# A graph network's first layer with its source blocks laid out by whole tiles: 67 tiles of edges for 70

### Which function is being tuned?

```python
q = (z @ Wq + bq).reshape(L, H, D)      # L = 512 nodes, H = 8 heads, D = 64
k = (z @ Wk + bk).reshape(L, H, D)
v = (z @ Wv + bv).reshape(L, H, D)
scores = jnp.einsum('ehd,ehd->eh', q[row], k[col]) * scale + bias
m = jax.ops.segment_max(scores, row, num_segments=L)
p = jnp.exp(scores - m[row])
ssum = jax.ops.segment_sum(p, row, num_segments=L)
alpha = p / ssum[row]
out = jax.ops.segment_sum(alpha[:, :, None] * v[col], row, num_segments=L)
return out.reshape(L, C) @ Wo + bo
```

### Which lines change?

A block now begins at a whole tile and no longer at an even one, so `ST` is 67. The block's number is kept for each tile and not for each pair: 67 entries, 12 in a word, in six words. TensorE looks the block up for every tile in all four loops that use it, and loads the words again ahead of three of them. The groups of gathers are 14, 14, 14, 14 and 11 tiles.

```diff
-ST = ET + 2 * NT - 2
-PAIRS = ST // 2
+ST = ET + NT - 1
+PER_WORD = 12
+WORDS = -(-ST // PER_WORD)
...
-    GROUPS = [range(lo, lo + 14) for lo in range(0, ST, 14)]
+    GROUPS = [range(lo, min(lo + 14, ST)) for lo in range(0, ST, 14)]
...
-        words = [pe.value_load(st["words"][0:1, k:k + 1]) for k in range(4)]
-
-        def block_of(pair):
-            return (words[pair // 9] >> (2 * (pair % 9))) & 3
+        def load_words():
+            return [pe.value_load(st["words"][0:1, k:k + 1]) for k in range(WORDS)]
+
+        def block_of(words, t):
+            return (words[t // PER_WORD] >> (2 * (t % PER_WORD))) & 3
+
+        words = load_words()
...
-            if t % 2 == 0:
-                counts = ps[:, bass.ds(block_of(t // 2), 1), :].rearrange("p o c -> p (o c)")
+            counts = ps[:, bass.ds(block_of(words, t), 1), :].rearrange("p o c -> p (o c)")
...
+        words = load_words()
         for g, tiles in enumerate(GROUPS):
...
-                if t % 2 == 0:
-                    sums = sum_psum[:, bass.ds(block_of(t // 2), 1), :].rearrange("p o c -> p (o c)")
+                sums = sum_psum[:, bass.ds(block_of(words, t), 1), :].rearrange("p o c -> p (o c)")
...
+        words = load_words()
         pe.wait_ge(sem["blo"], 1)
         for g, tiles in enumerate(bound_tiles):
             for t in tiles:
-                if t % 2 == 0:
-                    bounds = bound_hl[:, bass.ds(block_of(t // 2), 1)].rearrange("p o k h -> p (o k h)")
+                bounds = bound_hl[:, bass.ds(block_of(words, t), 1)].rearrange("p o k h -> p (o k h)")
...
+        words = load_words()
         for t in range(ST):
-            if t % 2 == 0:
-                of = block_of(t // 2)
-                out = ps[:, bass.ds(of + 4, 1), :].rearrange("p o c -> p (o c)")
-                den = ps[:, 3, bass.ds(of * H0, H0)]
+            of = block_of(words, t)
+            out = ps[:, bass.ds(of + 4, 1), :].rearrange("p o c -> p (o c)")
+            den = ps[:, 3, bass.ds(of * H0, H0)]
...
-    for k in range(9):
+    for k in range(PER_WORD):
         pool.memset(o.place[:, :, k:k + 1], float(4 ** k)).then_inc(o.sem["place"], 1)
...
-    dve.tensor_scalar(o.total[:], ps[:, 7, 2 * P:2 * P + NT], float(2 * P - 1), None, ALU.add).then_inc(s["total"], 1)
+    dve.tensor_scalar(o.total[:], ps[:, 7, 2 * P:2 * P + NT], float(P - 1), None, ALU.add).then_inc(s["total"], 1)
...
-    dve.tensor_scalar(o.pad[:], o.total[:], 8, 8, ALU.logical_shift_right, ALU.logical_shift_left).then_inc(s["pad"], 1)
+    dve.tensor_scalar(o.pad[:], o.total[:], 7, 7, ALU.logical_shift_right, ALU.logical_shift_left).then_inc(s["pad"], 1)
...
-    dve.tensor_scalar(tile_node[:].rearrange("p (t k) -> p t k", k=2),
-                      block[:, 0:PAIRS].unsqueeze(2).to_broadcast([P, PAIRS, 2]), float(P), None, ALU.mult)
-    dve.wait_ge(s["place"], 9)
+    dve.tensor_scalar(tile_node[:], block[:, 0:ST], float(P), None, ALU.mult)
+    dve.wait_ge(s["place"], PER_WORD)
```

More of the change, by code:

```diff
@@ L519, in _ @@
             if t % 5 == 0:
-                own = slice(t, t + 5)
-                dve.tensor_tensor(local[:, own, :], cx.iota_h[:, 0:P].unsqueeze(1).to_broadcast([P, 5, P]),
-                                  src_local[:, own].unsqueeze(2).to_broadcast([P, 5, P]), ALU.is_equal
+                own = slice(t, min(t + 5, ST))
+                n = own.stop - own.start
+                dve.tensor_tensor(local[:, own, :], cx.iota_h[:, 0:P].unsqueeze(1).to_broadcast([P, n, P]),
+                                  src_local[:, own].unsqueeze(2).to_broadcast([P, n, P]), ALU.is_equal
                                   ).then_inc(sem["local"], 1)
@@ L531, in guard_arguments @@
             own = slice(GROUPS[g][0], GROUPS[g][-1] + 1)
+            n = len(GROUPS[g])
             dve.wait_ge(s_sg[g], 16 * len(GROUPS[g]))
@@ L534, in guard_arguments @@
             dve.wait_ge(sem["s"], g + 1)
-            dve.tensor_tensor(diff[:, own], s[:, own], top[:].unsqueeze(1).to_broadcast([P, 14, H0]), ALU.subtract
+            dve.tensor_tensor(diff[:, own], s[:, own], top[:].unsqueeze(1).to_broadcast([P, n, H0]), ALU.subtract
                               ).then_inc(sem["diff"], 1)
@@ L540, in guard_arguments @@
             for m in range(M):
-                dve.tensor_scalar(arg[:, g % 2, m], diff[:, own], m * GUARD_STEP, GUARD_STEP, ALU.add, ALU.min
+                dve.tensor_scalar(arg[:, g % 2, m, 0:n], diff[:, own], m * GUARD_STEP, GUARD_STEP, ALU.add, ALU.min
                                   ).then_inc(sem["arg"], 1)
@@ L620, in exponentials @@
             act.wait_ge(sem["arg"], M * (g + 1))
-            act.activation(w[:, g % 2].rearrange("p t m h -> p m t h"), arg[:, g % 2], ACT.Exp, scale=1.0 / GUARD_T
+            n = len(GROUPS[g])
+            act.activation(w[:, g % 2, 0:n].rearrange("p t m h -> p m t h"), arg[:, g % 2, :, 0:n], ACT.Exp, scale=1.0 / GUARD_T
                            ).then_inc(sem["w"], 1)
@@ L908, in __init__ @@
         self.ones = cx.sb(tag + "_ones", [P, P], BF16, stack)
[L909 to L912, removed]
+        self.first_i = cx.sb(tag + "_first_i", [P, WORDS * PER_WORD], I32, stack)
+        self.first = cx.sb(tag + "_first", [P, WORDS * PER_WORD], F32, stack)
+        self.place = cx.sb(tag + "_place", [P, WORDS, PER_WORD], F32, stack)
+        self.packed = cx.sb(tag + "_packed", [P, 2, WORDS * PER_WORD], F32, stack)
         self.blk = cx.sb(tag + "_blk", [P, ET], I32, stack)
@@ L923, in __init__ @@
         self.skip = cx.sb(tag + "_skip", [P, ET], F32, stack)
-        self.tile_f = cx.sb(tag + "_tile_f", [P, 3, 36], F32, stack)
+        self.tile_f = cx.sb(tag + "_tile_f", [P, 3, WORDS * PER_WORD], F32, stack)
         names = ("fill", "half", "tri", "iota", "consts", "blk", "mask", "count", "per_tile", "rank", "total", "pad", "base",
@@ L932, in order_pool @@
     pool.memset(o.tri_f[:], 1.0).then_inc(o.sem["fill"], 1)
-    pool.iota(o.first_i[:], pattern=[[1, 36]], base=0, channel_multiplier=0).then_inc(o.sem["iota"], 1)
+    pool.iota(o.first_i[:], pattern=[[1, WORDS * PER_WORD]], base=0, channel_multiplier=0).then_inc(o.sem["iota"], 1)
     pool.wait_ge(o.sem["fill"], 1)
@@ L1007, in order_tiles @@
     s = o.sem
-    dve.tensor_scalar(o.tile_f[:, 0, :], o.first[:], float(2 * P), o.base[:, 1:2], ALU.mult, ALU.is_ge
+    dve.tensor_scalar(o.tile_f[:, 0, :], o.first[:], float(P), o.base[:, 1:2], ALU.mult, ALU.is_ge
                       ).then_inc(s["tile"], 1)
@@ L1011, in order_tiles @@
         dve.wait_ge(s["tile"], b - 1)
-        dve.tensor_scalar(o.tile_f[:, 2, :], o.first[:], float(2 * P), o.base[:, b:b + 1], ALU.mult, ALU.is_ge
+        dve.tensor_scalar(o.tile_f[:, 2, :], o.first[:], float(P), o.base[:, b:b + 1], ALU.mult, ALU.is_ge
                           ).then_inc(s["tiles"], 1)
@@ L1018, in order_tiles @@
     block = o.tile_f[:, NT % 2, :]
-    dve.tensor_scalar(tile_node[:].rearrange("p (t k) -> p t k", k=2),
-                      block[:, 0:PAIRS].unsqueeze(2).to_broadcast([P, PAIRS, 2]), float(P), None, ALU.mult)
-    dve.wait_ge(s["place"], 9)
+    dve.tensor_scalar(tile_node[:], block[:, 0:ST], float(P), None, ALU.mult)
+    dve.wait_ge(s["place"], PER_WORD)
     dve.tensor_tensor(o.packed[:, 0, :], block, o.place[:].rearrange("p a k -> p (a k)"), ALU.mult).then_inc(s["pack"], 1)
     dve.wait_ge(s["pack"], 1)
-    dve.tensor_reduce(o.packed[:, 1, 0:4], o.packed[:, 0, :].rearrange("p (a k) -> p a k", k=9), AX.X, ALU.add
+    dve.tensor_reduce(o.packed[:, 1, 0:WORDS], o.packed[:, 0, :].rearrange("p (a k) -> p a k", k=PER_WORD), AX.X, ALU.add
                       ).then_inc(s["pack"], 1)
     dve.wait_ge(s["pack"], 2)
-    dve.tensor_copy(words[:], o.packed[:, 1, 0:4])
+    dve.tensor_copy(words[:], o.packed[:, 1, 0:WORDS])
 def order_tensor(pe, cx, o):
@@ L1889, in build_program @@
                 st["row_i"] = cx.sb("row_i", [P, ET], I32, layer0)
-                st["words"] = cx.sb("words", [P, 4], I32, layer0)
+                st["words"] = cx.sb("words", [P, WORDS], I32, layer0)
                 st["top"] = cx.sb("top", [P, H0], F32, layer0)
```

### Where does the old version spend its time?

How to read it: one execution, slowest core, us unless ns; L and a number is a source line. 1 busy time by engine, 2 the same in 40 slices (tenths; PEclk the granted TensorE clock), 3 DMA queues, 4 the chain that set the end, 5 groups by cost and what they waited for, 6 DMA issues and landing times. The chain is left out here.

```text
span 1192.2 us, 13349 instructions
## 1 busy us (share of the span) xinstructions
PE 967.2 (81%) x4457; PEld 755.9 (63%) x4460; DVE 794.1 (67%) x1500; ACT 590.3 (50%) x761; POOL 393.0 (33%) x360
## 2 busy tenths in 40 slices
PE   3976673899679679897886965589999999999863
PEld 2742352555557558686765754578888888888652
DVE  6555883565465597369655454378888888888566
ACT  2462431111135356345532522477787788878451
POOL 5775787777000000000000002554454445441100
PEclk8987987799889789998987978699999999999987
DMA  6164003666400420100043013754454554441100
GB/s 211 39 260 182 4 3 101 189 193 190 107 1 1 167 80 1 36 1 1 1 150 97 1 53 100 212 106 97 94 99 94 96 98 96 98 88 35 27 1 35
DMA packets 49581, 102.69 MB, mean 86 GB/s; under 512 B 16384, under 2 KB 16384, under 8 KB 48896
## 3 DMA queue, kind: packets, MB, share of 16 engines
q0 software_dynamic: 24224, 52.54, 20.1%
q1 hardware_dynamic: 22672, 44.33, 10.7%
q10 hardware_dynamic: 2640, 5.24, 1.3%
HBM read 88.82 MB, written 13.27 MB: 86 GB/s over the span
## 5 line engine op out<-in xcount | busy, mean ns | idle before, releaser
L1586 POOL DMA_INDIRECT g<-xa_dram,src_i x64 | 70.5, 1102 | 553.1 <-POOLq L68 438.6
L185 PE MATMUL ps<-parts 128*128 128x512 f32 x792 | 197.6, 411 | 40.4 <-DVE parts L172 39.3
L185 PEld LDWEIGHTS ps<-parts 128*128 128x128 f32 x792 | 156.8, 200 | 80.6 <-DVE parts L172 27.3
L1592 POOL DMA_INDIRECT g<-xb_dram,dst_i x64 | 100.7, 1573 | 55.3 <-DMA g<-xa_dram,src_i 45.9
L142 PE MATMUL ps<-W2h,hh 128*128 128x512 f32 x256 | 101.3, 396 | 4.8 <-DVE hl L1633 4.8
L142 PE MATMUL ps<-W2h,hl 128*128 128x512 f32 x256 | 101.0, 394 | 0.0
L142 PE MATMUL ps<-W2l,hh 128*128 128x512 f32 x256 | 100.9, 394 | 0.0
L1720 PE MATMUL ps<-oh,mh 128*128 128x512 f32 x256 | 99.8, 390 | 1.1 <-DVE ml L1652 1.1
L1720 PE MATMUL ps<-oh,ml 128*128 128x512 f32 x256 | 99.6, 389 | 0.0
L498 POOL DMA_INDIRECT s<-s_dram,pair_i x70 | 75.2, 1075 | 31.5 <-issue 21.0
L725 PE MATMUL ps<-xT,local_f 128*128 128x512 f32 x140 | 79.1, 656 | 4.6 <-DVE xT L593 4.2
(11 more groups left out here) (340 smaller groups left out, 2207.1 us busy)
## 6 DMA issues: line engine op xcount, KB each, us to landing
s_dram<-wB SPq DMA_DIRECT2D x4, 2048.0 KB, 7.6
wB<-in_L_gnn_W_dram SPq DMA_DIRECT2D x4, 2048.0 KB, 11.5
wA<-in_L_gnn_W_dram SPq DMA_DIRECT2D x3, 2048.0 KB, 9.6
wB<-in_L_gnn_W_dram SPq DMA_DIRECT2D x1, 4096.0 KB, 15.0
wB<-in_edge_attr_dram SPq DMA_DIRECT2D x1, 2048.0 KB, 7.6
wA<-in_L_gnn_Wfc_dram SPq DMA_DIRECT2D x1, 2048.0 KB, 20.7
s<-s_dram,pair_i POOLq DMA_INDIRECT x70, 2.4
wA<-v_dram,dst_s POOLq DMA_INDIRECT x70, 3.7
```

What stands on the lines that cost most here:

```text
L185: m = pe.matmul(self.ps[:, bank + n, :], a[:, i % 2, 0, cols], b[:, i % 2, 1, :], start=first and j == 0, stop=last and j == 2)
L1586: pool.indirect_dma_start(g[:, b % 2, u, :], None, st["xa_dram"], Offset(ap=cx.src_i[:, tile:tile + 1], axis=0)).then_inc(s_a[(b % 2) * B ...
L1592: pool.indirect_dma_start(g[:, b % 2, u, :], None, st["xb_dram"], Offset(ap=cx.dst_i[:, tile:tile + 1], axis=0), compute_op=ALU.add).then_ ...
```

### What were the times without the change?

| what | value |
|---|---|
| median of three runs | 1196.78 us (1194.82 to 1197.63) |
| the profiled execution, by itself | 1194.15 us |
| its span | 1192.2 us, 13349 instructions |
| TensorE matmul busy | 967.2 us (81%) |
| VectorE busy | 794.1 us (67%) |
| ScalarE busy | 590.3 us (50%) |
| GpSimd busy | 393.0 us (33%) |
| mean granted TensorE clock | 0.907 of full speed |
| score gathers, first to last | 106.55 us to 202.8 us of the span |
| value gathers, first to last | 203.10 us to 299.0 us |

### Did it help?

Run time went up by 1.0%.

The changed kernel takes 1208.1 us (median of four runs, 1206.1 to 1210.34) against 1195.8 us of the kernel before, timed beside it: a ratio of 1.0104 with a 95% interval of 1.0077 to 1.013, so 12.3 us slower. The forecast was 7.6 us faster.

A forecast was written before the change was run, and what follows sets the result against it. GpSimd's score, then value gathers were taken to bound layer 0's edge stage. Savings of 4.1, 4.0 and 0.5 us make 8.6; less about 1 us for lookups, net 7.6: 1196.78 becomes 1189.2 us, range 1185.5 to 1193.5.

The forecast's parts named there:

- 32 more lookups add about 1 us there: Bounds, between sums and exponentials: 67 lookups for 35 add about 1 us to 70 small matmuls in 4.77 us.
- The reload: TensorE's six words, loaded four times: put at some tenths of a us.
- the net of 7.6 us: Whole kernel: 8.6 us gained, against about 1 us for lookups in the bounds and some tenths for reloads.
- The lookups in the node sums: Node sums: no cost named; lookups were said to hide in counts and final loop and show in the bounds.
- Score gathers, 4.1 us less: GpSimd's score gathers, layer 0 edge stage: three tiles fewer at 1.375 us each save 4.1 us.
- Value gathers, 4.0 us less: GpSimd's value gathers: 12 issued ahead, the other 58 become 55, at 1.34 us each, saving 4.0 us.
- Lookups hide in the counts: Count loop: the doubled lookups cost nothing, hidden in VectorE's slack of 9.25 us before the last group.
- The last group with 11 tiles, 0.5 us less: Last group, 11 tiles for 14: arguments, exponential and sums get shorter by some 0.5 us.
- Lookups hide in the final loop: Final loop: the doubled lookups hide behind matmuls that last 1.08 us a tile.
- The prediction's own case for a slower kernel: Register work does not hide: final-loop tile 1.43 us, bounds and reloads 3.5 us, kernel 1199 us; chance of slower 0.03.

### Why was the prediction wrong?

**The main cause.** In the bounds each lookup of a block costs TensorE's queue about 0.32 us (shift, mask, operand setup, matmul), and the change puts 67 of them, freshly worked out, between 67 small matmuls on the path: the bounds went from 4.77 us to 21.4 us. The matmuls themselves need 0.029 us a tile: with one block number for all tiles in node sums and bounds they took 1.95 us, and the kernel 0.9892 of the time before, where the change as made takes 1.0104. The kernel before paid for shift and mask in its first loop only and kept 35 numbers in registers. With its four words loaded again ahead of each later loop, nothing else changed, it went to 1204.1 us from 1194.15 (ratio 1.008), and its bounds to 11.2 us. So of the 16.6 us in the bounds 6.4 us come from working the numbers out again and 10.2 us from having 67 of them for 35. By kind of work the same 16.6 us are about 4.4 us for 32 more operand setups at 0.136 us and 12.3 us for 67 shifts and masks at 0.18 us.

**The step that failed: "32 more lookups add about 1 us there".** This was a term of the sum for the bounds, and it measured 16.6 us with the reload. The only row behind it was 70 matmuls in 4.77 us, 68 ns each, and no working led from there to 1 us. That row held 35 operand setups and no shift or mask: by it alone, at 0.136 us a setup, 32 more are 4.4 us. What it could not price is what the change added: with the numbers kept from an earlier loop 32 bounds took 4.3 us (0.135 us each), with shift and mask in place 35 took 11.2 us (0.32 us each). The reload was put at some tenths, which the net of 7.6 us did not even hold. Its real price was that no number worked out before it was used again. The lookups in the node sums were put at nothing; in the last group they took 2.4 us.

The page "Perfetto Trace Analysis" of the Trainium skill, section "Sequencer Loop", says that a sequencer reads one instruction after the other, pushes engine instructions into a queue and executes control instructions itself. The trace agrees: ahead of nearly each of these weight loads stand 0.21 us of idle time with no releaser, and in the kernel with one block number for all tiles the 67 bounds stand in one piece of 1.95 us.

**Score gathers, 4.1 us less: sized rightly, but given back.** They were issued 3.1 us sooner, and VectorE got the last group at 205.10 us for 204.99. The slower node sums (14 tiles in 4.6 us, 189.31 to 193.93, for 1.1) delayed TensorE's edge sums, behind which the load of W2 (2 MB of the layer's weights) waits; it moved from 191.95 to 195.98 us and met the last score gathers. With the load held back until they had landed, the last gather took 3.1 us to reach VectorE and not 6.4. In the kernel before it took 3.1 us too. With one block number in sums and bounds the load stood at 191.58 us again and the group started 4.05 us sooner than before. The size is right within what traces of the same gathers differ by, 3.1 us. The prediction did not ask what else waits for TensorE in this stretch.

The Trainium skill says in "DMA: Bandwidth & Descriptors", section "Issuing engines are not separate DMA queues", that transfers started by different engines run on the same 16 DMA engines and interleave. The trace agrees: the load comes from the sync engine's queue and the gathers from GpSimd's, and the last gather took 6.4 us for 3.1 from its start to VectorE beside it.

**Value gathers, 4.0 us less: right.** From the first scaled rows to the last, 82.9 us became 79.0 us, and 78.6 to 79.3 us in the three other kernels with 67 tiles. The late start does not matter to this: 12 tiles lay ready, and GpSimd idled 24.2 us.

**Lookups hide in the counts: right.** Behind that loop VectorE still waited 6.4 us for the last score gathers, so the gathers and not the lookups set its time.

**The last group with 11 tiles, 0.5 us less: half right.** Arguments and exponential took 0.3 us less; the sums behind them took 2.4 us more, for the lookups.

**Lookups hide in the final loop: right.** A tile takes 1.08 us there as before (245.31 to 246.39 us), though each has its own lookup. The prediction's own case for a slower kernel, to which it gave a chance of 0.03, put another 0.35 us a tile into this loop, 3.5 us into bounds and reloads, and 1199 us. It had the right kind of cost and nearly its size, mostly in the wrong loop: what matters is how long the matmuls are beside which the queue works. A tile of 1.08 us hides a lookup, bounds of 16 columns and 0.029 us each do not.

The parts add up: +0.1, -0.3, +2.4, +16.7 and -3.9 us make +15.0, and the spans differ by 14.9 us.

### What carries over to other kernels?

Before a change touches address arithmetic in registers, look at the order of the queue and not at the source: a build that keeps a computed number for later loops makes a lookup look nearly free, and here a reload brought the whole arithmetic back in every loop. Price such work by instructions in the queue (here about 0.1 us for each operand setup and 0.18 us for a shift and a mask), and ask loop by loop whether the engine has longer work beside it; where it does not, keep the numbers of an earlier loop. Whether the same work ahead of a wait would cost nothing was not tried. An experiment on computed registers is itself read from the instructions that were built: an edit that seems to move arithmetic can leave it out. When a loop on one engine gets slower, list which transfers wait for that engine, since a load that moves by 4 us can hold up gathers that nobody touched.

### What did the runs show of the hardware?

- A lookup cost 0.32 us in the bounds at 67 and at 35 lookups. Its parts by three rows: 0.029 us a matmul with no lookup (1.95 us for 67), 0.135 us with an operand setup (4.3 us for 32), 0.32 us with shift and mask as well (21.4 us for 67).
- TensorE's granted clock does not show in it: 67 bounds took 1.95 us and 21.4 us, both at a granted clock of 0.50. The 70 bounds of the kernel before took 66 ns each up to 216 us, at 0.91, and 64 ns each behind it, at 0.50.
- With a load of 2 MB issued 2.7 us ahead of the last score gather it took that gather 6.4 us from start to VectorE, and 6.8 us at 2.4 us ahead; with the load issued behind it, or 6.2 to 9.9 us ahead, 3.1 to 3.2 us.
- GpSimd took 0.94 to 2.28 us for score gathers of one kind in the kernel before. Twenty of the 70 took over 1.0 us, and beside each of them VectorE was at work; all 16 during which VectorE did nothing were short. The longest falls on the same tile in the kernel with one block number and on others in the changed kernel. This moved the end of the score gathers by 3.1 us between the changed kernel and the one with the load held back, whose gathers are the same (the last starts at 198.70 us and at 195.62 us). Whether VectorE is the cause was not tried, and it sets a limit to what one trace says of this stage.
